# Attention, second layer norm, gate and choice as one unrolled block

### Which function is being tuned?

```python
# TOK = 256 * 16 = 4096 tokens of width 512, float32, 16 tokens (a patch) to a batch entry
h = tokenizer(x, adj, w1, w2, wp)
# 8 heads of 64; q and k are projected to 32; q = softmax over the 32, k = softmax over the 16 tokens
h = h + attention(layernorm(h), W_in, b_in, Wq, Wk, Wv, W_out, b_out)

def ffn(x, gate_weight, w1, b1, w2, b2):            # x = layernorm(h), E = 16 experts
    k = Sx // num_experts * CAPACITY                # 16 // 16 * 2 = 2 tokens an expert and entry
    logits = jnp.einsum('bsd,de->bse', x, gate_weight)
    affinity = jax.nn.softmax(logits, axis=-1).transpose(0, 2, 1)
    gating, index = jax.lax.top_k(affinity, k)
    x_in = jnp.take_along_axis(x[:, None, :, :], index[..., None], axis=2)
    h = jax.nn.gelu(jnp.einsum('bekd,edh->bekh', x_in, w1) + b1[None, :, None, :])
    x_e = jnp.einsum('bekh,ehd->bekd', h, w2) + b2[None, :, None, :]
    # gating * x_e is added onto zeros at the rows of index
h = h + ffn(layernorm(h), gate_weight, w1, b1, w2, b2)
```

### What does the change do?

Routing and choice move into the attention block, whose loops over blocks are unrolled on every engine. The second layer norm, the turns, the gate product and the store of the normed rows of block b are done in stage b of block b + 1; for the last block the norm is done tile by tile. All turned products now share two banks of ps_turn in one order that all engines know (TURN). The gate product is cut into four column tiles of 128 columns each. The choice is made by halves of 128 batch entries: the first half ahead of stage b of block 6, the second at the end. h is held in 4 slots of a block each and reloaded. The raw weights of the first expert are loaded during attention, and the expert block splits the second weight after the first turned rows. Removed lines that only moved are left out below.

```diff
+def turn_order():
+    for t in range(TILES):
+        yield "rows", 0, t
+    for quad in range(QUADS):
+        yield "keys", 0, quad
+    for t in range(TILES):
+        yield "rows", 1, t
+    for b in range(ABLOCKS):
+        ahead = b + 1 < ABLOCKS
+        if ahead:
+            for quad in range(QUADS):
+                yield "keys", b + 1, quad
+            for t in range(2):
+                yield "q", b, t
+        for step in range(TILES + 3):
+            if step < TILES and (step >= 2 or not ahead):
+                yield "q", b, step
+            if step < TILES and b >= 1:
+                yield "normed", b - 1, step
+            if step == TILES + 1 and b >= 1:
+                yield "logits", b - 1, 0
+            if b + 2 < ABLOCKS:
+                for t in TURN_STEPS.get(step, ()):
+                    yield "rows", b + 2, t
+            if step == TILES + 2 and b == ABLOCKS // HALVES:
+                yield "affinity", 0, 0
+    for t in range(TILES):
+        yield "normed", ABLOCKS - 1, t
+    yield "logits", ABLOCKS - 1, 0
+    yield "affinity", 1, 0
+TURN_STEPS = {TILES: (0,), TILES + 1: (1, 2), TILES + 2: (3,)}
+TURN_ORDER = tuple(turn_order())
+TURN = {key: (n % 2, n // 2) for n, key in enumerate(TURN_ORDER)}
...
+                    sp.wait_ge(out_added, TILES * (b + 1))
+                    sp.dma_start(out_blocks[b], rows_of(b)).then_inc(h_stored, 16)
+                    sp.wait_ge(normed2, LAST_GROUP[b] + 1)
+                    sp.dma_start(row_blocks[b], hn2[:]).then_inc(row_stored, 16)
+                    if b + H_SLOTS < ABLOCKS:
+                        sp.wait_ge(h_stored, 16 * (b + 1))
+                        load_h(b + H_SLOTS)
                     if b == 0:
+                        for w, w_to in ((w1, w1_in), (w2, w2_in)):
+                            sp.dma_start(w_to[:], w[0].rearrange("(k p) n -> p k n", p=P)).then_inc(expert_loaded, 16)
...
+                def turn_normed(b, t):
+                    group = [n for n, (gb, lo, hi) in enumerate(NORM_GROUPS) if gb == b and lo <= t < hi][0]
+                    pe.wait_ge(normed2, group + 1)
+                    bank = bank_of("normed", b, t)
                     for k in range(KD):
+                        last = nc.tensor.transpose(ps_turn[:, bank, k * P:(k + 1) * P], hn2[:, t, k * P:(k + 1) * P],
+                                                   ident[:])
+                    last.then_inc(turned[bank], 1)
...
+                def logits(b):
+                    if b == 0:
+                        pe.wait_ge(gate_loaded, 16)
+                    for t in range(TILES):
+                        wait_turn_free(pe, "normed", b, t)
+                    bank = bank_of("logits", b, 0)
+                    for k in range(KD):
+                        for n in range(NQ):
+                            cols = hnT2[:, k, :].rearrange("p (b s) -> p b s", s=PATCH)[:, :, NQ * n:NQ * n + NQ]
+                            last = nc.tensor.matmul(ps_turn[RT * n:RT * n + EXPERTS, bank, 0:P], gate[:, k, :], cols,
+                                                    start=(k == 0), stop=(k == KD - 1))
+                    last.then_inc(turned[bank], 1)
...
+                def stage_b(b):
+                    ahead = b + 1 < ABLOCKS
                     for step in range(TILES + 3):
+                        if step < TILES and (step >= 2 or not ahead):
+                            turn_q(b, step)
                         if 1 <= step <= TILES:
+                            score(b, step - 1)
+                        if step < TILES and b >= 1:
+                            turn_normed(b - 1, step)
                         if 2 <= step <= TILES + 1:
+                            mix(b, step - 2)
+                        if step == TILES + 1 and b >= 1:
+                            logits(b - 1)
+                        if b + 2 < ABLOCKS:
                             for t in TURN_STEPS.get(step, ()):
+                                turn_rows(b + 2, t)
+                        if step == TILES + 2 and b == PER_HALF:
+                            turn_affinity(0)
+                        if step == TILES + 2 and not ahead:
+                            turn_normed(b, 0)
                         if step >= 3:
+                            out(b, step - 3)
...
+                def layernorm2(group):
+                    b, lo, hi = NORM_GROUPS[group]
+                    dve.wait_ge(std2_done, group + 1)
+                    chain(nc.vector.reciprocal(rstd2[:, lo:hi], rstd2[:, lo:hi]))
+                    if b and lo == 0:
+                        dve.wait_ge(row_stored, 16 * b)
+                        for t in range(TILES):
+                            wait_turned(dve, "normed", b - 1, t)
+                    for t in range(lo, hi):
+                        last = nc.vector.tensor_scalar(hn2[:, t, :], rows_of(b, t, t + 1).squeeze(1),
+                                                       mean_var2[:, t:t + 1, 0], rstd2[:, t:t + 1],
+                                                       ALU.subtract, ALU.mult)
+                    last.then_inc(normed2, 1)
...
+                for b in range(ABLOCKS):
+                    centre_q(b)
+                    if b == PER_HALF + 1:
+                        centre_affinity(0)
+                    if b >= 1:
+                        layernorm2(LAST_GROUP[b - 1])
+                    norm_q(b)
+                    if b + 2 < ABLOCKS:
                         layernorm(b + 2)
+                    if b == PER_HALF + 1:
+                        norm_affinity(0)
+                    if b + 1 < ABLOCKS:
+                        centre_k(b + 1)
+                        norm_k(b + 1)
+                    if b == PER_HALF + 2:
+                        choose(0)
+                    stage_b(b)
+                    if b + 1 < ABLOCKS:
+                        variances(LAST_GROUP[b])
+                layernorm2(LAST_GROUP[ABLOCKS - 1])
+                copy_logits(ABLOCKS - 1)
+                centre_affinity(1)
+                norm_affinity(1)
+                choose(1)
...
+                        sp.dma_start(w1_in[:], w1[e].rearrange("(k p) n -> p k n", p=P)).then_inc(w1_loaded, 16)
                         sp.wait_ge(w2_low, KD * e)
+                        sp.dma_start(w2_in[:], w2[e].rearrange("(k p) n -> p k n", p=P)).then_inc(w2_loaded, 16)
                         sp.wait_ge(out_copied, PICKS * (e - 1) + 2)
                     sp.dma_start(b2_sb[:, u], b2_row[e].broadcast_to([P, D])).then_inc(w2_loaded, 16)
...
-                for n in range(2 * KD):
+                for n in range(KD):
                     split_w(0, 0, n)
                 for j in range(PICKS):
                     split_x(0, 0, j)
+                for n in range(KD, 2 * KD):
+                    split_w(0, 0, n)
...
```

More of the change, by code:

```diff
@@ L818, in attention_block @@
         bias_added = sem("bias_added")
-        turned = sem("turned")
-        turn_copied = sem("turn_copied")
+        turned = [sem(f"turned{s}") for s in range(2)]
+        turn_free = [sem(f"turn_free{s}") for s in range(2)]
+        hnT_high = sem("hnT_high")
         proj_filled = sem("proj_filled")
@@ L887, in _ @@
+                pool.wait_ge(pair_cleared, 2)
                 for i in range(2):
@@ L910, in _ @@
             def _(pe):
[L911 to L920, removed]
+                order = iter(TURN_ORDER)
@@ new lines, in bank_of, with turn_rows @@
+                def bank_of(*key):
+                    assert next(order) == key
+                    bank, n = TURN[key]
+                    if n:
+                        pe.wait_ge(turn_free[bank], n)
+                    return bank
+                def turn_rows(b, t):
+                    pe.wait_ge(normed, b + 1)
+                    bank = bank_of("rows", b, t)
+                    for k in range(KD):
+                        last = nc.tensor.transpose(ps_turn[:, bank, k * P:(k + 1) * P], hn[:, t, k * P:(k + 1) * P],
+                                                   ident[:])
+                    last.then_inc(turned[bank], 1)
@@ L937, in stage_a @@
-                def stage_a(b, turns, first=False):
-                    pe.wait_ge(turn_copied, turns + TILES)
-                    if first:
+                    last.then_inc(turned[bank], 1)
[3 more added lines that the diff above has]
+                    bank = bank_of("normed", b, t)
+                    for k in range(KD):
+                        last = nc.tensor.transpose(ps_turn[:, bank, k * P:(k + 1) * P], hn2[:, t, k * P:(k + 1) * P],
+                                                   ident[:])
+                    last.then_inc(turned[bank], 1)
@@ new lines, in turn_affinity, with stage_a @@
+                def turn_affinity(c):
+                    pe.wait_ge(logit_copied, PER_HALF * (c + 1))
+                    bank = bank_of("affinity", c, 0)
+                    for s in range(PATCH):
```

(160 more changed lines are left out.)

663 lines of the change are left out of this document (258 added, 405 removed).

### Where does the old version spend its time?

One profiled execution on the slowest core, in us unless ns is written; L12 is line 12 of the kernel. 1 busy time (PEld: TensorE's weight loads), 2 busy tenths in 40 slices (PEclk: granted clock), 3 DMA queues, 4 the chain that ended last, 5 costly groups with the idle time before them and its releaser, 6 DMA issues. The chain is left out here.

```text
span 2290.3 us, 41135 instructions
## 1 busy us (share of the span) xinstructions
PE 2143.7 (94%) x16240; PEld 1443.3 (63%) x16240; DVE 1054.6 (46%) x1498; ACT 1249.0 (55%) x1752; POOL 278.4 (12%) x279
## 2 busy tenths in 40 slices
PE   6999999999999999999999994899897758999998
PEld 4666776555555555555555553676775427888886
DVE  6666886422322333223232233466665444555553
ACT  4666778765666666666666662322322225665664
POOL 1111110000000000000000001101000012434442
PEclk9999999999999999999999996999999878999999
DMA  8999999112221221211122103100001235767764
GB/s 328 332 334 344 335 365 346 54 54 70 70 63 56 69 69 60 69 60 47 58 69 69 57 22 143 57 19 37 18 18 37 106 124 171 188 183 185 204 179 74
DMA packets 182569, 294.30 MB, mean 128 GB/s; under 512 B 9189, under 2 KB 116312, under 8 KB 171736
## 3 DMA queue, kind: packets, MB, share of 16 engines
q1 hardware_dynamic: 155352, 189.74, 25.4%
q0 software_dynamic: 27136, 103.41, 14.1%
HBM read 189.83 MB, written 103.28 MB: 128 GB/s over the span
## 5 line engine op out<-in xcount | busy, mean ns | idle before, releaser
L525 ACT ACTIVATE hidden<-ps_hid 128x1024 f32<-128x1024 f32 x416 | 403.8, 1023 | 353.9 <-PE ps_hid L387 353.9
L690 DVE TENSOR_TENSOR g_sb<-ps_g,g_sb 128x512 fp32r<-128x512 f32 x208 | 143.9, 692 | 684.7 <-ACT g_sb L533 684.7
L411 PE MATMUL ps_h<-wfold_b,g_sb 128*128 128x512 f32 x1536 | 387.6, 401 | 0.0
L411 PEld LDWEIGHTS ps_h<-wfold_b,g_sb 128*128 128x128 f32 x1536 | 278.6, 188 | 161.9 <-issue 106.4
L339 PE MATMUL ps_y<-xs,adjT 32*128 32x512 f32 (+1 forms) x5120 | 303.2, 392 | 9.1 <-DVE xs L611 9.1
L339 PEld LDWEIGHTS ps_y<-xs,adjT 32*128 32x128 f32 (+1 forms) x5120 | 232.4, 164 | 84.6 <-issue 19.0
L411 PE MATMUL ps_h<-wfold_a,g_sb 128*128 128x512 f32 x960 | 242.5, 401 | 0.0
L411 PEld LDWEIGHTS ps_h<-wfold_a,g_sb 128*128 128x128 f32 x960 | 174.1, 188 | 102.4 <-issue 67.8
L397 PE MATMUL ps_g<-hidden,w2pair 128*32 128x512 f32 x1664 | 222.4, 607 | 1.3 <-ACT y_out L475 1.3
L387 PE MATMUL ps_hid<-y_split,w1t 32*128 32x512 f32 x2496 | 201.8, 426 | 1.2 <-ACT hidden L525 1.2
L1640 PE MATMUL ps_hid<-pickedT,w_sb 128*128 128x512 f32 x768 | 192.2, 400 | 1.6 <-DVE pickedT L1749 1.6
(11 more groups left out here) (153 smaller groups left out, 2275.4 us busy)
## 6 DMA issues: line engine op xcount, KB each, us to landing
x_in<-in_x SPq DMA_DIRECT2D x32, 1656.0 KB, 11.0
y_dram<-y_out POOLq DMA_DIRECT2D x32, 1024.0 KB, 7.0
w_in<-in_L_ffn_w SPq DMA_DIRECT2D x32, 1024.0 KB, 6.9
y_dram<-y_out POOLq DMA_DIRECT2D x32, 640.0 KB, 7.9
y_turned<-y_dram SPq DMA_DIRECT2D x32, 640.0 KB, 5.5
y_turned<-y_dram SPq DMA_DIRECT2D x64, 256.0 KB, 3.0
y_turned<-y_dram SPq DMA_DIRECT2D x32, 512.0 KB, 4.7
wp_in<-in_L_tok_wp SPq DMA_DIRECT2D x32, 256.0 KB, 3.7
```

Source lines behind the costliest of these rows:

```text
L411: last = nc.tensor.matmul(ps_h[:, s, :], g_sb[:, u, a, cols], wfold_at(v, 2 * n + c), start=(n == 0 and c == 0 and m == 0), stop=(n == STE ...
L525: nc.scalar.activation(hidden[:, i % 2, 2 * half:2 * half + 2, :], ps_hid[:, 2 * half:2 * half + 2, :], ACT.Gelu).then_inc(gelu_done, 1)
L690: nc.vector.tensor_tensor(g_sb[:, i % 2, PART_LOW, :], ps_g[:, i % 2, :], high(g_sb[:, i % 2, PART_HIGH, :]), ALU.subtract).then_inc(g_low, 1)
```

### How fast was the old version?

| what | before |
|---|---|
| median of 3 runs | 2291.42 us |
| lowest, highest | 2291.22, 2293.52 us |
| the profiled execution: own time | 2291.94 us |
| the profiled execution: span | 2290.3 us |
| TensorE (PE) busy | 2143.7 us, 94% |
| VectorE (DVE), ScalarE (ACT) busy | 1054.6 us (46%), 1249.0 us (55%) |
| GpSimd (POOL) busy | 278.4 us, 12% |
| mean granted TensorE clock | 0.975 |

### What happened to the run time?

New time over old: 0.9839, so faster.

| what | before | after |
|---|---|---|
| median | 2292.26 us (4 runs) | 2256.69 us (4 runs, 2253.34 to 2260.26) |
| ratio after / before | | 0.9839, 95% interval 0.9826 to 0.9851 |
| the profiled execution: own time | 2291.94 us | 2256.91 us |
| the profiled execution: span | 2290.3 us | 2255.2 us |
| PE busy | 2143.7 us, 94% | 2125.5 us, 94% |

The account below looks back on a forecast made before the run. The prediction took the kernel between attention and the first expert to be bound by latency, with TensorE paying in attention; -57 + 21 - 5 = -41 us took 2291.4 to 2250 us, range 2234 to 2270 us.

Parts of the forecast that it names:

- 57 us less between attention and experts: Stretch from attention's last statistics to the chosen row numbers: 76.7 us shrinks to a tail of about 20 us.
- 21 us more in attention: Attention block: 16 us of added TensorE work, 4 us of first-half choice and 1 to 2 us of norm.
- 5 us less in the experts: Start of the expert stage: reordered weight splits and the early load return about 5 us.
- the softmax was put at 4 us: Tail after the last output tile: the routing softmax that must still follow takes 4 us.
- the choice at 5.5 us: Tail after the last output tile: the half-width choice takes 5.5 us, estimated from 0.60 us per full-width step.
- only one tile was to be normed and turned after the last output: Tail: one tile's norm, turn and copy still follow, about 4 us with the root's wait.
- a quieter gather: Expert stage: the gather may gain another 1 us from a quieter DMA; not in the sum.
- Its first term: Attention, TensorE: turns and logits add 3.5 us a block, 1.2 us falls into waits: 2.3 x 7 = 16 us.
- a block of 33 us: Attention: TensorE, busy 36.26 of 40 us, has about 3 us free per block of this length.
- The norm ahead of the last block's query softmax: Attention's last block: a norm placed before its query softmax costs 1 to 2 us.
- The shared banks: Two turn banks, 35 added uses: 1.3 us more TensorE wait each adds 45 us, ending at 2295 us; slower 0.03.
- the first half's choice stands on VectorE ahead of the scores of one block, 4 us: Attention: the first half's choice on VectorE precedes one block's scores and costs 4 us.

### Why was the prediction right, and the term that was mis-sized?

The forecast was 2250 us, from 2234 to 2270; measured were 2256.69 us. It was added up from three parts: 57 us less between attention and experts, 21 us more in attention, 5 us less in the experts. The spans of the two profiled executions show 59.9 us less, 31.8 us more and 9.0 us less. That the sum came within 7 us is in part luck: attention cost 10.8 us more than forecast, and the two gains together were 6.9 us larger.

The main cause of the gain is the serial stretch between attention and experts. It was to lose 57 us and lost 59.9 us, from 78.6 to 18.7 us, because seven of the eight blocks' norm, turns and gate and the first half's choice no longer stand in it. Within the tail the softmax was put at 4 us and took 2.5 us, and the choice at 5.5 us and took 5.7 us; only one tile was to be normed and turned after the last output, and it was two. The gate product in column tiles is a part of the gain and not its main cause: put alone into the kernel before, it gave 13.6 us in that stretch and 12.4 us by the medians, and with the product in one tile again the changed kernel took 2270.95 us, still 20.6 us less than the kernel before.

The experts' start was to give 5 us by reordered splits and early loads, with perhaps 1 us more from a quieter gather outside the sum. The expert block is 9.0 us shorter, and with its loads and order put back it was 9.7 us longer, so all of it is theirs; which of the two gives how much was not tried. Three steps make up 8.5 of the 9.0 us. TensorE turns the first gathered rows 9.9 us after the block's first load, against 11.5 us before and 11.7 us with loads and order put back. From there to the first product it takes 5.8 us, against 10.6 and 10.8 us, and in the timeline ScalarE no longer splits the second weight ahead of the turned rows: that is the 5 us of the forecast. And the first twelve products take 3.02 us, against 5.14 and 5.48 us, as TensorE has the full clock there (granted 1.00 from 1865 us on, against 0.50 before the change from 1890 to 1904 us); the forecast left that out.

The work moved under attention was to cost 21 us and cost 31.8 us. Its first term nearly held. Norm, turns and gate of a block were put at 2.3 us times seven and cost 2.6 us a block; with turns and gate left out of seven blocks the period was 44.1 us (once 44.4 us), at the 44.4 us of before, so unrolling, the norm and the stores together cost nothing that shows. TensorE has 2.58 us of new turns and 1.07 us of gate there, and about 1 us of it falls into old waits. (The forecast spoke of a block of 33 us; the period is 44.4 us.) The norm ahead of the last block's query softmax was to cost 1 to 2 us; with the first half done at the end attention was 17.2 us longer than before, and seven blocks at 2.6 us fill that already, so nothing is left for it. The shared banks, named as the strongest way to a slower kernel, cost one new wait of 1.06 us a block.

The step that failed is "the first half's choice stands on VectorE ahead of the scores of one block, 4 us". The choice stands ahead of the scores of one block, but the softmax stands ahead of those of the block before it, and the turns on TensorE lengthen a third. Together they cost 13.3 us. That much shorter was attention from its third block on with the first half done at the end; of the 14.6 us of the whole stretch, 1.3 us lie ahead of it, where the two kernels do the same. The parts are these:

- The turns lengthened one block by 1.3 us.
- The softmax, not priced at all, made the scores of its block come 6.2 us late. Its one multiply with both inputs in SBUF ended only after GpSimd's bias addition; it took 4.24 us, where 0.42 us is its length. The key maxima behind it began 5.1 us after the key projections, against 1.1 us in the next block: 4.0 of the 6.2 us. The other 2.2 us went at the lower clock: TensorE waited for 3.3 us, and from within this wait on it was granted 0.50, its lower level of 1.2 GHz, for 6.5 us and more. With the softmax moved a few steps, past that addition, the scores came 0.1 us late (8.80 against 8.67 us), and the granted clock was 1.00 there.
- The choice takes 5.7 us on VectorE, TensorE's scores came 5.1 us late, and the last part of attention was 5.6 us longer than with the first half done at the end. Here too the clock fell to 0.50 within TensorE's wait, of 4.7 us, and products took up to 1.8 times as long (16 score products 1.24 us against 0.73 us, four turns 1.08 us against 0.60 us).

How much the clock adds is not fixed. The same multiply of 4.24 us and the same wait of 3.3 us made the scores 6.2 us late in the changed kernel, 5.1 us with the gate product in one tile, and 4.6 us with the experts' start put back. The mean granted clock of the 20 us from 1706 us on shows why in the last of these: 0.91, or about 3.4 us at the lower level and not 6.5.

So VectorE, busy for 47% of the span, was the engine that set the end wherever the first half's work was put directly ahead of the scores. In the open the same work costs 7.6 us. Done at the end, the kernel took 2250.7 us against 2256.7 us: hiding the first half was a loss inside a large gain. The intervals of the two ratios overlap a little (0.9804 to 0.9836 and 0.9826 to 0.9851), so the size by the medians is loose; by the traces it is 13.3 us against 7.6 us.

The Trainium skill, in "SBUF — State Buffer", section "Who interferes with whom", says that a VectorE instruction with two SBUF inputs contends with a GpSimd instruction that reads SBUF, and that the one that comes second is blocked for the other's whole instruction. The trace agrees: the multiply, which came second, ended 0.3 us after the addition, while the reciprocal with one SBUF input, wholly beside the addition, took 0.25 us as it does at the end.

Why the lower clock began where it did was not tried. It is shown that it set in during waits of TensorE of 3.3 and 4.7 us, and that it was 1.00 from 1463 to 1785 us, over both places, in the kernel that does the first half at the end.

### What carries over to other kernels?

A serial stage whose work is spread over engines that still have waits is worth hiding: here, with both halves' choice at the end, about 52 us of a 78.6 us stretch were saved for 17.2 us more in attention. Hide in front of an engine's next step only what that engine would otherwise wait out; a chain of small VectorE steps directly ahead of the bounding engine's products was paid nearly in full here, and where the bounding engine's clock fell behind it, partly again. Before placing a VectorE step with two SBUF inputs, look in the timeline for what GpSimd does at that time.

### What did the runs show of the hardware?

- A VectorE multiply of 128x256 with both inputs in SBUF took 4.23 or 4.24 us in four kernels that start it 0.57 us after a GpSimd addition of 128x2048 (4.52 us), and 0.42 us otherwise. Maxima read from PSUM beside the same addition, in the kernel with the softmax moved, kept their 0.69 us.
- Sixteen gate products of 128 columns in four column tiles took 1.07 us at the full clock, four products of 512 columns 3.61 us (a row of the timeline counts each of these products twice: x32 and x8). That is 3.4 times as fast. The Trainium skill, in "TensorEngine Tiling (Array Packing)", section "Theoretical Speedup", gives up to 4 times for a dimension of at most 32; the gate has 16 columns for its 16 experts, and the trace stays under that bound.
- In the changed kernel the granted clock fell to 0.50 during a TensorE wait of 3.3 us and stayed there for 6.5 us and more; in the kernel with the softmax moved, where that wait was gone, it was 1.00 from 1704 to 1718 us.
